# Where the scan stage's convolutions and step sizes run: POOL or DVE

### What does this kernel compute?

```python
x, z = split(h @ Win)
x = silu(sum(xp[:, k:k+L] * Wconv[:, k] for k in range(4)) + bconv)   # convolution
dbc = x @ Wx
dt = softplus(dbc[..., :32] @ Wdt + bdt)                              # step size
dA = exp(dt[..., None] * A)
dBx = dt[..., None] * Bm[:, :, None, :] * x[..., None]
hc = dA_t * hc + dBx_t ; y = einsum('bdn,bn->bd', hc, C_t)            # scan over time
y = (y + Dp * x) * silu(z) ; out = y @ Wout
```

### What was edited?

The 24 later convolutions and all 32 step sizes are issued by DVE, between the steps, and no longer by POOL. A convolution on POOL was 7 operations (a product and three pairs of product and sum); on DVE it is 4 (a product and three fused multiply-adds). POOL keeps only the DMA issues of this stage. The semaphore dt_p is now dt_v, and the waits on it and on cv_op follow the new counts.

```diff
 def scan_gpsimd(g):
-    def conv(c, dt): ...
-    def step_size(u): ...
-    step_size(0)
-    for u in range(NU):
-        c, dt = divmod(u, KT)
-        if dt == 0 and c >= 1:
-            load_xl(c - 1, 0)
-            load_xl(c - 1, 1)
-        if c < 3 and 1 <= dt <= 4:
-            conv(c + 1, 2 * (dt - 1))
-        if u + 1 < NU:
-            step_size(u + 1)
-        if c < 3 and 1 <= dt <= 4:
-            conv(c + 1, 2 * (dt - 1) + 1)
...
+    for c in range(4):
+        for j in (0, 2):
+            load_xl(c, j)
+            load_xl(c, j + 1)
+            add_out(c, j)
+            add_out(c, j + 1)

 def scan_vector(v):
     v.wait_ge(hln_ok, NJ)
+    v.wait_ge(spilled, 16 * KT)
+    for i in range(4):
+        v.wait_ge(xa_out[i], 16 * 8)
...
+    def conv(c, dt):
+        i = 8 * c + dt
+        w = WCV[c // 2]
+        v.wait_ge(xz_s, 3 * (i + 1))
+        if i >= 1:
+            v.wait_ge(xs_ok, i)
         v.tensor_scalar(XC[:], XZB[:, 3:3 + L], w[:, dt * 4 + 3:dt * 4 + 4], None, ALU.mult).then_inc(cv_op, 1)
         for k in range(3):
+            v.wait_ge(cv_op, 4 * i + k + 1)
             v.scalar_tensor_tensor(XC[:], XZB[:, k:k + L], w[:, dt * 4 + k:dt * 4 + k + 1], XC[:],
                                    ALU.mult, ALU.add).then_inc(cv_op, 1)
+    def step_size(u):
+        c, dt = divmod(u, KT)
+        v.wait_ge(sp_s, 4 * (u + 1))
+        if u >= 2:
+            v.wait_ge(da_ok, N * (u - 1))
+        v.tensor_add(DT[u % 2][:], SPL[:], SPR[:]).then_inc(dt_v, 1)
+        v.wait_ge(dt_v, 2 * u + 1)
+        v.wait_ge(xs_ok, u + 1)
+        if u >= 2:
+            v.wait_ge(bx_v, N * (u - 1))
+        v.tensor_mul(U[u % 2][:], DT[u % 2][:], XS[c % 2][:, dt * L:(dt + 1) * L]).then_inc(dt_v, 1)
+    for dt in range(KT):
+        conv(0, dt)
+    step_size(0)
...
     # in the loop over the steps, after project(m) and gate:
+    if c < 3 and 1 <= dt <= 4 and n in (5, 11):
+        conv(c + 1, 2 * (dt - 1) + (0 if n == 5 else 1))
+    if n == 8 and u + 1 < NU:
+        step_size(u + 1)
```

More of the change, by code:

```diff
@@ L1134, in build_program @@
         sp_s = sem("sp_s")
-        dt_p = sem("dt_p")
+        dt_v = sem("dt_v")
         da_ok = sem("da_ok")
@@ L1347, in out_product, with dt_vroduct @@
                 mm.then_inc(pb_mm, 1)
-            def dt_product(j):
+            def dt_vroduct(j):
                 c, dt = divmod(j, KT)
@@ L1382, in scan_tensor @@
             dbc_product(0)
-            dt_product(0)
+            dt_vroduct(0)
             for u in range(NU):
@@ L1387, in scan_tensor @@
                     if n == 1 and u + 1 < NU:
-                        dt_product(u + 1)
+                        dt_vroduct(u + 1)
                     if c < 3 and 1 <= dt <= 4 and n in (2, 6):
@@ L1415, in x_evict @@
                 if i >= 1:
-                    s.wait_ge(cv_op, 4 * i if i <= 8 else 32 + 7 * (i - 8))
+                    s.wait_ge(cv_op, 4 * i)
                 if i >= 8:
@@ L1425, in x_silu @@
                 i = 8 * c + dt
-                s.wait_ge(cv_op, 4 * (i + 1) if i < 8 else 32 + 7 * (i - 7))
+                s.wait_ge(cv_op, 4 * (i + 1))
                 s.activation(XS[c % 2][:, dt * L:(dt + 1) * L], XC[:], AF.Silu,
@@ L1440, in softplus @@
                 if u >= 1:
-                    s.wait_ge(dt_p, 2 * u - 1)
+                    s.wait_ge(dt_v, 2 * u - 1)
                 s.activation(SPL[:], PA[:, :], AF.Abs, bias=bias).then_inc(sp_s, 1)
@@ L1455, in decay @@
                 if n == 0:
-                    s.wait_ge(dt_p, 2 * u + 1)
+                    s.wait_ge(dt_v, 2 * u + 1)
                 s.activation(DA[m % 4][:], DT[u % 2][:], AF.Exp, scale=ACOL[c // 2][:, dt * N + n:dt * N + n + 1]).then_inc(da_ok, 1)
@@ L1511, in scan_vector @@
             v.wait_ge(par_in, 16 * 14)
[L1512 to L1516, removed]
+            def conv(c, dt):
[4 more added lines that the diff above has]
+                    v.wait_ge(xs_ok, i)
                 v.tensor_scalar(XC[:], XZB[:, 3:3 + L], w[:, dt * 4 + 3:dt * 4 + 4], None, ALU.mult).then_inc(cv_op, 1)
                 for k in range(3):
-                    v.wait_ge(cv_op, 4 * dt + k + 1)
+                    v.wait_ge(cv_op, 4 * i + k + 1)
                     v.scalar_tensor_tensor(XC[:], XZB[:, k:k + L], w[:, dt * 4 + k:dt * 4 + k + 1], XC[:],
                                            ALU.mult, ALU.add).then_inc(cv_op, 1)
+            def step_size(u):
[12 more added lines that the diff above has]
+            step_size(0)
             def inject(m):
@@ L1526, in inject @@
                 if n == 0:
-                    v.wait_ge(dt_p, 2 * u + 2)
+                    v.wait_ge(dt_v, 2 * u + 2)
                 if dt == 0 and n % 4 == 0:
```

### Where does the old version spend its time?

One profiled execution on the slowest core, in us unless ns is written; L12 is line 12 of the kernel. 1 busy time (PEld: TensorE's weight loads), 2 busy tenths in 40 slices (PEclk: granted clock), 3 DMA queues, 4 the chain that ended last, 5 costly groups with the idle time before them and its releaser, 6 DMA issues.

```text
span 4988.2 us, 36660 instructions; the slowest of 8 cores (4966.5 to 4988.2 us)
## 1 busy us (share of the span) xinstructions
PE 2456.6 (49%) x8656; PEld 906.5 (18%) x8656; DVE 3495.0 (70%) x3595; ACT 1789.1 (36%) x2718; POOL 878.1 (18%) x485
## 2 busy tenths in 40 slices
PE   5477766718997852333334333443334333344327
PEld 2123333303442311001001110110001000012103
DVE  1536666473233466899999999989999999433662
ACT  4245555202211132443444444444444444133202
POOL 1000110210000013255203460146400000000000
PEclk9678888859998986566656665566656555655556
DMA  3301343383437642200021000310004000301001
GB/s 85 34 1 18 36 43 29 21 94 122 148 120 117 115 127 68 79 11 9 6 82 42 9 9 3 106 21 9 7 4 118 4 5 13 101 22 43 1 0 68
DMA packets 214112, 242.84 MB, mean 49 GB/s; under 512 B 146737, under 2 KB 146929, under 8 KB 207697
## 3 DMA queue, kind: packets, MB, share of 16 engines
q0 software_dynamic: 144592, 93.03, 14.1%
q1 hardware_dynamic: 69314, 147.48, 9.1%
HBM read 273.88 MB, written 57.16 MB: 66 GB/s over the span
## 4 chain that ended last, share of the span: by engine, by line
DVE 39%; PE 27%; issue 21%; ACT 6%; DMA 5%; DVEq 1%; POOL 1%; ACTq 0%; SPq 0%; POOLq 0%
DVE H L1544 21%; PE PS L564 3%; PE PS L929 2%; PE PS L916 2%; PE PS L1335 2%; PE PS L919 2%; DMA W2E<-L_ffn_w 2%; DVE DBX L1550 2%; DVE YLN L371 1%; PE PS L352 1%; DVE X L1011 1%; PE PS L1679 1%; PE PS L832 1%; PE PS L466 1%; PE PS L452 1%
## 5 line engine op out<-in xcount | busy, mean ns | idle before, releaser
L1376 PE MATMUL PS<-DBX,EYEB 128*128 128x512 bf16 x1024 | 462.4, 551 | 1416.9 <-DVE DBX L1550 1416.4
L1457 ACT ACTIVATE DA<-DT,ACOL 128x1024 bf16<-128x1024 bf16 x512 | 582.1, 1148 | 428.7 <-DVE H L1544 424.9
L1544 DVE TENSOR_TENSOR_SCAN H<-DA,ZEROB,DBX 128x1024 bf16<-128x1024 bf16 x256 | 650.4, 2541 | 32.5 <-ACT CARRY L1461 31.9
L1544 DVE TENSOR_TENSOR_SCAN H<-DA,CARRY,DBX 128x1024 bf16<-128x1024 bf16 x256 | 625.8, 2445 | 20.1 <-ACT DA L1457 19.7
L1532 DVE TENSOR_TENSOR DBX<-U,BREP 128x1024 bf16<-128x1024 bf16 x512 | 538.6, 1052 | 21.9 <-DMA CREP<-bc_rows 20.5
L1550 DVE TENSOR_TENSOR DBX<-H,CREP 128x1024 bf16<-128x1024 bf16 x512 | 426.3, 833 | 0.1
L1335 PE MATMUL PS<-HLN,WIN 128*128 128x512 bf16 x1024 | 332.9, 496 | 127.4 <-DMA WXB<-L_attn_m_Wx 100.1
L1376 PEld LDWEIGHTS PS<-DBX,EYEB 128*128 128x128 bf16 x1024 | 72.3, 102 | 1775.0 <-issue 1762.7
L1206 POOL TENSOR_TENSOR XC<-XC,XCT 128x1024 f32<-128x1024 f32 x72 | 290.9, 4040 | 10.7
L1211 POOL TENSOR_TENSOR DT<-SPL,SPR 128x1024 bf16<-128x1024 f32 x32 | 85.6, 2674 | 1004.3 <-ACT SPL L1447 1004.3
L564 PE MATMUL PS<-ZLN,WHD 128*128 128x512 bf16 x768 | 198.5, 415 | 3.0 <-ACT ZLN L497 3.0
(11 more groups left out here) (257 smaller groups left out, 4708.7 us busy)
## 6 DMA issues: line engine op xcount, KB each, us to landing
WIN<-wmsc SPq DMA_DIRECT2D x80, 256.0 KB, 2.6
SW1H<-wfsc SPq DMA_DIRECT2D x64, 256.0 KB, 2.6
SW3H<-wfsc SPq DMA_DIRECT2D x64, 256.0 KB, 2.9
SW2C<-wfsc SPq DMA_DIRECT2D x32, 512.0 KB, 5.6
W1E<-L_ffn_w POOLq DMA_DIRECT2D x8, 2048.0 KB, 25.0
W2E<-L_ffn_w POOLq DMA_DIRECT2D x8, 2048.0 KB, 16.0
BREP<-bc_rows SPq DMA_DIRECT2D x16, 1024.0 KB, 6.3
CREP<-bc_rows SPq DMA_DIRECT2D x16, 1024.0 KB, 8.7
```

The costliest lines, as they stand in the source:

```text
L1376: mm = t.matmul(P2[u % 2][:, half * QC:(half + 1) * QC], EYEB[:], DBX[m % 3][:, half * QC:(half + 1) * QC], start=(n == 0), stop=(n == N - 1))
L1457: s.activation(DA[m % 4][:], DT[u % 2][:], AF.Exp, scale=ACOL[c // 2][:, dt * N + n:dt * N + n + 1]).then_inc(da_ok, 1)
L1544: v.tensor_tensor_scan(H[m % 3][:], DA[m % 4][:], DBX[m % 3][:], ZEROB[:, 0:1] if c % 2 == 0 else CARRY[:, k:k + 1], ALU.mult, ALU.add).th ...
```

### What were the times without the change?

| | |
|---|---|
| time, median of 3 runs | 4989.1 us |
| time of the profiled execution | 4990.07 us |
| its span on the slowest core | 4988.2 us |
| busy in the span: DVE | 3495.0 us (70%) |
| PE | 2456.6 us (49%) |
| ACT | 1789.1 us (36%) |
| POOL | 878.1 us (18%) |
| chain that ended last | DVE 39%, PE 27%, issue 21%, ACT 6%, DMA 5% |
| largest line of that chain | DVE H L1544 (the scan), 21% |
| longest single wait of DVE for ACT in the steps | 9.8 us (scan, for CARRY) |

### What did the forecast say?

DVE was taken to bound the scan stage. An idle POOL giving back 342 us, less about 180 us of work taken over and some 5 us of waits, meant about 155 us off: 4834 us, range 4805 to 4870 us.

### Did it help?

The kernel now needs 3.2% less time.

The changed kernel takes 4825.2 us (median of 4 runs, lowest 4817.0) against 4989.4 us: the ratio is 0.9683, with a 95% interval from 0.9647 to 0.9719.

The account below looks back on a forecast made before the run.

Parts of the forecast that it names:

- DVE sets the pace, so more work on it would cost time by itself: Scan stage: 512 steps' scans, injections and projections hold DVE 2241.1 us; more instructions on this bounding engine alone cost time.
- What an idle POOL gives back: Scan stage: if POOL and DVE hinder each other, 512 steps at their POOL-idle durations save DVE 342 us.
- What DVE takes over: Scan stage: 24 convolutions and 32 step sizes moved to DVE cost at most 217 us, estimated at 180 us.
- New waits: Scan stage: convolution inputs leave ACT several steps earlier, so few new waits are expected, some 5 us in all.
- The other side: Scan stage: 24 inserted convolutions each wait 9.8 us for ACT, 235 us total, ending about 5069 us; slower's chance 0.03.
- The sum: Whole kernel: net gain of 125 to 162 us, taken as about 155 us off, giving 4834 us.

### Why was the prediction right?

**The main cause.** While POOL works on tensors that it reads from SBUF, DVE's operations on SBUF tensors stand still for a time that depends on POOL's operation: 0.79 us for a product of 128x1024 fp32 (96 products alone on POOL made the stretch 76.0 us longer), 2.0 us for a sum, if products cost the same beside sums. At a step size of POOL, DVE lost 2.17 us to a sum recorded with 2.34 us and 1.86 us to a multiplication recorded with 2.26 us. Before the change this made 512 scans, injections and projections cost 2241.1 us of DVE's busy time; with POOL idle they cost 1891.0 us. The work that moved costs DVE itself about 180 us. The difference, 170 us, is the 170.6 us by which the stretch of the steps, from the first scan to the last projection, became shorter. That the hindrance and not a shorter convolution is the cause was shown by running the old convolution's 7 operations on POOL for nobody beside the changed kernel: the stretch grew by 218.5 us and the kernel took 5039.3 us, above the 4990.3 to 5004.5 us of the kernel before beside it. With the step sizes alone put back on POOL the stretch grew by 59.0 us. That it is the reading follows from 168 fills in place of those operations, which left DVE's busy time at 2020.90 against 2020.74 us.

The Trainium skill (SBUF — State Buffer, Who interferes with whom) says that a DVE instruction with two SBUF inputs contends with a GpSimd instruction that reads SBUF and not with one that only writes it; by the same page of the Trainium skill (Summary: rules for kernel authors) the second one to issue blocks fully until the first has finished. These runs agree on each point: 218.5 us for operations that read, nothing for fills, and injections of 2.76 us that end half a microsecond behind POOL's sum.

**"DVE sets the pace, so more work on it would cost time by itself": right.** DVE was busy in 2209.1 of the stretch's 2269.1 us before and in 2020.7 of 2098.5 us after. The inserted work is paid in full: 350.1 us given back less 180 us inserted are the 170 us gained.

**What an idle POOL gives back, forecast 342 us: 350.1 us.** The step was right. The 8 us come from taking one step with POOL idle in two decimals (2.35, 0.67 and 0.69 us); the means over 512 steps are 2.344, 0.666 and 0.683 us, and 512 times 0.017 us is 8.7 us.

**What DVE takes over, bounded by 217 us and estimated at 180 us: 180 us.** A convolution puts the next scan off by 4.83 us and a step size by 2.07 us. As supposed, the first product (0.75 us) and the bf16 multiplication (0.69 us) take about half of a tap (1.28 us). That the two agree to the microsecond is partly luck: the inserted operations themselves are busy for 170 us, and the other 10 us are pauses between operations that need each other.

**New waits, forecast at 5 us: only those pauses.** DVE's idle time in the stretch went from 60.0 to 77.8 us, and that lies inside the inserted chains, where an operation needs the one in front of it: 8.5 us between the two halves of the step sizes and some 8 us in the convolutions. DVE's waits for ACT are as before: 32.6 us for the carries (one column of H each, which ACT copies) after 31.9, 18.4 us for the decays after 19.9.

**The other side, that each of 24 convolutions on DVE waits for ACT's eviction (its copy of the input product out of PSUM) as long as DVE's worst wait, 9.8 us: it did not come.** The waits of DVE's convolutions for the eviction are 39.0 us in all in the changed kernel, all of them by the 8 convolutions of the first chunk, in front of the steps; before these 8 waited for 41.7 us. None of the 24 inserted ones waited, since ACT had evicted their input while DVE was still at the steps in front: one such copy ended at 2238.1 us, and its convolution began at 2248.7.

**The sum.** Forecast 155 us, measured 164 us by the medians and 158 us by the ratio (0.0317 x 4989.4). The profiled stretch has 170.6 us: the forecast was lower by those 8 us of decimals, by 5 us for waits that were already in the 180 us, and by some 2 us of rounding.

### What carries over to other kernels?

When an engine that sets the pace shows one and the same operation with two durations, look at what the other engines do during the long ones before believing that work moved off it is free: here one step size on POOL cost DVE 4.0 us where DVE does it itself in 2.07. The price of helping work on POOL can be read from the trace as the excess of DVE's durations, summed over a stage, and it does not show as idle time or as a wait. Fills on POOL cost DVE's scans, injections and projections nothing here; other work that does not read SBUF was not tried.

### What was not expected of the hardware?

- POOL's recorded durations say little of what it costs: in the middle of a convolution a sum was recorded with 4.12 us, of which 2.0 us was its own turn at DVE's cost, and a product with 1.89 us for 0.79.
- The scan is held like the simple two-input operations: it took 4.20 us in place of 2.34 behind a bf16 multiplication of POOL.
- The hindrance also reaches DVE's own convolutions. Under the extra work on POOL, 12 of the 24 in the stretch ran beside it: their product took 1.52 us in place of 0.75, and their three taps 5.95 us in place of 4.06. That product reads one tensor of 128x1024 from SBUF and a single weight for each channel, so an operation of DVE need not read two such tensors to be held.
